# Probabilities of three attention heads turned by 32-partition VectorE transposes instead of TensorE's identity matmuls

### Which function is being tuned?

```python
x = x + gnn(layernorm(x), edge_index, ...)
# gnn, per head h:
alpha = einsum("ehc,ehc->eh", q[dst], k[src]) / sqrt(512)
ex = exp(alpha - segment_max(alpha, dst)[dst])
attn = ex / segment_sum(ex, dst)[dst]
agg = segment_sum(attn[:, :, None] * v[src], dst)
x_attn = agg.reshape(n, 4 * 512) + x @ Wskip + bskip
h = x_attn @ Wlin + blin + x_attn[:, :512]
# then: layer norm, residual, and a gated MLP on a few columns
```

### What was edited?

In the first three heads VectorE turns the probabilities: sixteen transposes per tile, each of 32 partitions and ten blocks of 32 columns, place the blocks into a new SBUF tile `whole`. One half of them comes at the end of a tile's own round, the other in the next round between the maximum and the product with the counts. ScalarE's high part and VectorE's remainder are then taken from `whole`, in two halves of 640 columns instead of groups of 512, 512 and 256. TensorE signals the outputs after each half, since `pT` has one buffer. VectorE takes the low parts of the side matmuls after the product instead of before it. The tiles of probabilities are padded to 1280 columns, and tT's ring shrinks from six tiles to five, for which the first side job moves from round 1 to round 2. The fourth head keeps its transposes on TensorE.

```diff
@@ -42,11 +42,15 @@
 ET = E // ER
 KC = D // P
 T_GROUPS = [(0, 4), (4, 4), (8, 2)]
-T_SLOT = [2, 3, 4, 5, 0, 1, 2, 3, 4, 5]
-T_SLOTS = 6
+T_SLOT = [1, 2, 3, 4, 0, 1, 2, 3, 0, 1]
+T_SLOTS = 5
 T_COLS = [(0, 512), (512, 512), (1024, N - 1024)]
 NS = -(-N // P)
 XW = NS * P
+Q = 4
+QR = P // Q
+HALVES = [(0, NS // 2), (NS // 2, NS)]
+PE_TURNED = 2 * NT * (H - 1)
 LAST_ROWS = N - (NS - 1) * P
 SPARE = 2 * ER
 RESULTS = 3
@@ -257,7 +261,8 @@
         pT = put("pT", [P, 2, NS, P], F32R)
         y = put("y", [P, 2, NS, D], F32R)
         maskb = put("maskb", [P, N], BF16)
-        prob = [put(f"prob{i}", [P, N], F32) for i in range(2)]
+        prob = [put(f"prob{i}", [P, XW], F32) for i in range(2)]
+        whole = put("whole", [P, NS, P], F32)
         assert at[0] <= nc.sbuf_usable_end, at[0] - nc.sbuf_usable_end
...
@@ -373,7 +379,7 @@
-        t_jobs = {1: [(1, 0), (1, 1)], 3: [(1, 2), (1, 3)], 5: [(2, 0)], 7: [(2, 1)]}
+        t_jobs = {2: [(1, 0), (1, 1)], 3: [(1, 2), (1, 3)], 5: [(2, 0)], 7: [(2, 1)]}
         next_jobs = {NT: [(0, 0), (0, 1)], NT + 1: [(0, 2), (0, 3)]}
@@ -420,6 +426,10 @@
         def t_bank(local, g, j):
             return ps_r[:, local % 2, T_GROUPS[g][1] * P * j:T_GROUPS[g][1] * P * j + T_COLS[g][1]]
+
+        def at_prob(last, d):
+
+            return prob[d % 2][0:R, 0:N]
         def g0_row(h):
             return g0[:, bass.ds(h, 1), :].rearrange("p h k -> p (h k)")
@@ -726,14 +736,21 @@
                                                bias=g0_now[:, c:c + 1])
                 ins.then_inc(rot_hi, 1)
-            def pt_high(h, d, groups):
+            def pt_high(d, groups):
                 for j in groups:
                     a, w = PT_GROUPS[j]
-                    m = 3 * (NT * h + d) + j
-                    act.wait_ge(pt_done, m + 1)
+                    act.wait_ge(pt_done, 3 * d + j + 1)
                     nc.scalar.activation(pT[:, 0, a:a + w, 0:R],
                                          ps_t[:, (3 * d + j) % 2, 0:w * R].rearrange("p (k r) -> p k r", k=w),
                                          ACT.Copy).then_inc(pt_hi, 1)
+
+            def whole_high(h, d):
+
+                act.wait_ge(turned, NT * h + d + 1)
+                for g, (a, b) in enumerate(HALVES):
+                    act.wait_ge(out_ps, 2 * (NT * h + d) + g + 1)
+                    nc.scalar.activation(pT[:, 0, a:b, :],
+                                         whole[:, a:b, :], ACT.Copy).then_inc(pt_hi, 1)
             def h_squares(t):
@@ -782,13 +799,13 @@
                         z_squares(d - 4)
                     if last and 0 <= d - 5 < NT:
                         feat_copy(d - 5)
-                    if 0 <= d - 2 < NT:
-                        pt_high(h, d - 2, [2])
+                    if last and 0 <= d - 2 < NT:
+                        pt_high(d - 2, [2])
                     if last and 0 <= d - 3 < NT:
                         h_squares(d - 3)
                     if d < NT:
                         act.wait_ge(nbias_ready, n + 1)
-                        nc.scalar.activation(prob[d % 2][0:R, :], prob[d % 2][0:R, :], ACT.Exp, scale=SCALE,
+                        nc.scalar.activation(at_prob(last, d), at_prob(last, d), ACT.Exp, scale=SCALE,
                                              bias=nbias[0:R, d:d + 1]).then_inc(exp_done, 1)
                         if not (last and d == NT - 1):
                             act.wait_ge(top_ready, n + 2)
@@ -801,8 +818,10 @@
                         rotating_hi(h, fill[last, "y", NT - 2 + d], "y", NT - 2 + d)
                     if last and 0 <= d - 4 < NT:
                         scale_rows(d - 4)
-                    if 0 <= d - 1 < NT:
-                        pt_high(h, d - 1, [0, 1])
+                    if last and 0 <= d - 1 < NT:
+                        pt_high(d - 1, [0, 1])
+                    if not last and 0 <= d - 1 < NT:
+                        whole_high(h, d - 1)
             with act.Fori(0, H - 1) as h:
                 head(h, False)
@@ -1067,20 +1086,40 @@
                         op0=ALU.add, op1=ALU.subtract)
                 ins.then_inc(rot_free, 1)
-            def pt_low(h, d, groups):
+            def pt_low(d, groups):
                 for j in groups:
                     a, w = PT_GROUPS[j]
-                    m = 3 * (NT * h + d) + j
-                    dve.wait_ge(pt_hi, m + 1)
+                    dve.wait_ge(pt_hi, PE_TURNED + 3 * d + j + 1)
                     nc.vector.tensor_tensor(pT[:, 1, a:a + w, 0:R],
                                             ps_t[:, (3 * d + j) % 2, 0:w * R].rearrange("p (k r) -> p k r", k=w),
                                             pT[:, 0, a:a + w, 0:R].bitcast(F32),
                                             ALU.subtract).then_inc(pt_free, 1)
+            def turn(h, d, half):
+
+                if not half:
+                    dve.wait_ge(pt_free, 2 * (NT * h + d) + 1)
+                blocks = prob[d % 2][:].rearrange("p (k r b) -> p r k b", r=Q, b=QR)
+                for r in (2 * half, 2 * half + 1):
+                    for q in range(Q):
+                        ins = nc.vector.transpose(whole[QR * r:QR * r + QR, :, QR * q:QR * q + QR],
+                                                  blocks[QR * q:QR * q + QR, r])
+                if half:
+                    ins.then_inc(turned, 1)
+
+            def whole_low(h, d):
+
+                for g, (a, b) in enumerate(HALVES):
+                    dve.wait_ge(pt_hi, 2 * (NT * h + d) + g + 1)
+                    nc.vector.tensor_tensor(pT[:, 1, a:b, :],
+                                            whole[:, a:b, :],
+                                            pT[:, 0, a:b, :].bitcast(F32),
+                                            ALU.subtract).then_inc(pt_free, 1)
+
             def add_out(h, d, last):
                 n = NT * h + d
-                dve.wait_ge(out_ps, n + 1)
+                dve.wait_ge(out_ps, len(HALVES) * (n + 2))
                 dve.wait_ge(zinv_ready, n + 1)
                 total_out = {"accum_out": stats[0:R, d, 0:1]} if last else {}
                 nc.vector.scalar_tensor_tensor(out=acc[0:R, d, :], in0=ps_o[0:R, :], scalar=zinv[0:R, d:d + 1],
@@ -1175,13 +1214,15 @@
             for c in range(KC):
                 rotating_lo(0, c - KC, "t", (0, c, 0))
+            for i in range(2):
+                link(nc.vector.memset(prob[i][:, N:XW], 0.0))
             def head(h, last):
                 for t in range(NT - 2):
                     rotating_lo(h, t, "y", t, last)
                 for d in range(NT + 5 if last else NT + 2):
                     n = NT * h + d
-                    if 0 <= d - 2 < NT:
-                        pt_low(h, d - 2, [2])
+                    if last and 0 <= d - 2 < NT:
+                        pt_low(d - 2, [2])
                     if last and 0 <= d - 3 < NT:
                         centre(d - 3)
                     if last and 0 <= d - 4 < NT:
@@ -1203,12 +1244,12 @@
                                                 SCALE, ALU.subtract, ALU.mult).then_inc(nbias_ready, 1)
                     if last and 0 <= d - 5 < NT:
                         results(d - 5)
-                    for local, g, half in side_fills(last, d):
-                        rotating_lo(h, local, "t", (g, half, h if g else h + 1), last)
+                    if not last and 0 <= d - 1 < NT:
+                        turn(h, d - 1, 1)
                     if d < NT:
                         dve.wait_ge(exp_done, n + 1)
-                        nc.vector.tensor_tensor_reduce(prob[d % 2][0:R, :], prob[d % 2][0:R, :],
+                        nc.vector.tensor_tensor_reduce(at_prob(last, d), at_prob(last, d),
                                                        count[0:R, d, 0:N], 1.0, 0.0, ALU.mult, ALU.add,
                                                        zsum[0:R, d:d + 1]).then_inc(prob_ready, 1)
                         dve.wait_ge(prob_ready, n + 1)
@@ -1217,14 +1258,20 @@
                                                 ALU.max).then_inc(zcl_ready, 1)
                         dve.wait_ge(zcl_ready, n + 1)
                         nc.vector.reciprocal(zinv[0:R, d:d + 1], zcl[0:R, d:d + 1]).then_inc(zinv_ready, 1)
+                    for local, g, half in side_fills(last, d):
+                        rotating_lo(h, local, "t", (g, half, h if g else h + 1), last)
                     if d < 2:
                         rotating_lo(h, fill[last, "y", NT - 2 + d], "y", NT - 2 + d, last)
                     if last and 0 <= d - 3 < NT:
                         residual(d - 3)
                     if 2 <= d < NT + 2:
                         add_out(h, d - 2, last)
-                    if 0 <= d - 1 < NT:
-                        pt_low(h, d - 1, [0, 1])
+                    if last and 0 <= d - 1 < NT:
+                        pt_low(d - 1, [0, 1])
+                    if not last and 0 <= d - 1 < NT:
+                        whole_low(h, d - 1)
```

(32 more changed lines are left out.)

### Where does the old version spend its time?

How to read it: one execution, slowest core, us unless ns; L and a number is a source line. 1 busy time by engine, 2 the same in 40 slices (tenths; PEclk the granted TensorE clock), 3 DMA queues, 4 the chain that set the end, 5 groups by cost and what they waited for, 6 DMA issues and landing times.

```text
span 1081.9 us, 13730 instructions
## 1 busy us (share of the span) xinstructions
PE 1041.7 (96%) x5213; PEld 852.2 (79%) x5213; DVE 543.3 (50%) x1349; ACT 334.7 (31%) x529; POOL 89.7 (8%) x256
## 2 busy tenths in 40 slices
PE   7999999999999999999999999999999999999993
PEld 5777777778888888888888888888888888877872
DVE  6998996532443443234434422443443235557676
ACT  4445644111332232122223211322222123334342
POOL 2120201000000000000000000000000000324244
PEclk9999999999999999999999999999999999999996
DMA  9745644300200020002002000200020001010110
GB/s 323 262 181 192 248 162 146 157 1 1 78 1 1 1 79 1 1 1 79 1 1 78 1 2 1 78 1 1 1 78 1 1 1 44 30 30 21 39 37 37
DMA packets 14972, 64.75 MB, mean 60 GB/s; under 512 B 1840, under 2 KB 2218, under 8 KB 11580
## 3 DMA queue, kind: packets, MB, share of 16 engines
q1 hardware_dynamic: 10300, 47.07, 12.5%
q0 software_dynamic: 4608, 16.78, 3.9%
HBM read 44.51 MB, written 19.34 MB: 59 GB/s over the span
## 4 chain that ended last, share of the span: by engine, by line
PE 78%; DVE 8%; issue 7%; ACT 3%; DMA 3%; POOL 1%; SPq 0%; DVEq 0%; ACTq 0%
PE ps_o L1239 9%; PE ps_o L1241 9%; PE ps_o L1240 9%; PE ps_r L1239 7%; PE ps_r L1240 7%; PE ps_r L1241 7%; PE ps_s L1241 7%; PE ps_s L1239 7%; PE ps_s L1240 6%; PE ps_t L1455 4%; PE ps_t L1239 1%; PE ps_t L1241 1%; PE ps_t L1240 1%; DVE onehot_src L836 1%; DMA early<-in_Wv 1%
## 5 line engine op out<-in xcount | busy, mean ns | idle before, releaser
L1239 PE MATMUL ps_s<-xT_hi,tT 128*128 128x512 f32 (+1 forms) x480 | 174.5, 364 | 0.0
L1241 PE MATMUL ps_s<-xT_hi,tT 128*128 128x512 f32 (+1 forms) x480 | 169.4, 353 | 0.0
L1240 PE MATMUL ps_s<-xT_lo,tT 128*128 128x512 f32 (+1 forms) x480 | 169.0, 352 | 0.0
L1239 PE MATMUL ps_o<-y,pT 128*128 128x512 f32 x400 | 156.5, 391 | 0.0
L1241 PE MATMUL ps_o<-y,pT 128*128 128x512 f32 x400 | 156.1, 390 | 0.0
L1240 PE MATMUL ps_o<-y,pT 128*128 128x512 f32 x400 | 155.9, 390 | 0.0
L734 ACT ACTIVATE pT<-ps_t 128x512 fp32r<-128x512 f32 (+1 forms) x120 | 58.8, 525 | 221.9 <-PE ps_t L1455 221.9
L791 ACT ACTIVATE prob<-prob,nbias 128x1250 f32<-128x1250 f32 x40 | 53.7, 1342 | 236.2 <-DVE nbias L1202 236.2
L1194 DVE CUSTOM_DVE_ANT_0 prob<-ps_s,maskb 128x1250 f32<-128x1250 f32 x40 | 58.2, 1455 | 118.4 <-issue 118.3
L1075 DVE TENSOR_TENSOR pT<-ps_t,pT 128x512 fp32r<-128x512 f32 (+1 forms) x120 | 68.5, 598 | 87.1 <-ACT pT L734 87.1
L1241 PEld LDWEIGHTS ps_s<-xT_hi,tT 128*128 128x128 f32 x480 | 90.8, 189 | 13.5
(11 more groups left out here) (241 smaller groups left out, 1728.4 us busy)
## 6 DMA issues: line engine op xcount, KB each, us to landing
products<-prod_parts POOLq DMA_DIRECT2D x32, 512.0 KB, 3.9
gbuf<-products SPq DMA_DIRECT2D x4, 2048.0 KB, 7.7
mbuf<-products SPq DMA_DIRECT2D x4, 2048.0 KB, 7.9
stage<-in_Wskip SPq DMA_DIRECT2D x4, 1024.0 KB, 5.7
stage<-in_Wq SPq DMA_DIRECT2D x3, 1024.0 KB, 10.0
stage<-in_Wk SPq DMA_DIRECT2D x3, 1024.0 KB, 6.6
stage<-in_Wv SPq DMA_DIRECT2D x3, 1024.0 KB, 4.7
stage<-in_Wlin SPq DMA_DIRECT2D x3, 1024.0 KB, 5.2
```

The source lines that it names most:

```text
L1239: nc.tensor.matmul(out_, a[0], b[0], start=start, stop=False)
L1240: nc.tensor.matmul(out_, a[0], b[1], start=False, stop=False)
L1241: return nc.tensor.matmul(out_, a[1], b[0], start=False, stop=stop)
```

### How fast was the old version?

| | before |
|---|---|
| median of 3 runs | 1084.77 us (1083.4 to 1086.65) |
| the profiled execution, its own time | 1083.65 us |
| its span | 1081.9 us |
| mean granted TensorE clock | 0.988 |
| busy: TensorE, VectorE, ScalarE, GpSimd | 1041.7, 543.3, 334.7, 89.7 us |
| share of the chain that ended last: TensorE, VectorE | 78%, 8% |

### What was predicted before the run?

TensorE was taken to bound the kernel where the change acts, busy 201.3 of 203 us. 1084.8 us less 33 for removed transposes plus 4 given back by VectorE-bound tiles made about 1055 us, range 1044 to 1085.

### Faster or slower?

New time over old: 0.9676, so faster.

| | before | after |
|---|---|---|
| median of 4 runs | 1085.06 us | 1050.13 us (1048.26 to 1051.03) |
| ratio, 95% interval | | 0.9676 [0.9656, 0.9696] |
| span of the profiled execution | 1081.9 us | 1046.5 us |
| busy: TensorE, VectorE, ScalarE | 1041.7, 543.3, 334.7 us | 1006.8, 778.5, 332.8 us |
| share of the chain: TensorE, VectorE | 78%, 8% | 59%, 30% |

The account below looks back on a forecast made before the run.

Parts of the forecast that it names:

- Removed: 1.1 us of TensorE per tile, 33 us in all.: TensorE, first three heads: ten transposes per tile leave the path, 1.1 us per tile, 33 us over 30 tiles.
- Added: sixteen VectorE transposes at about 0.49 us, 7.8 us per tile.: VectorE, each tile: sixteen transposes of 320 columns, about 0.49 us each by subtraction times, 7.8 us of turning.
- The strongest way to a slower kernel: VectorE transposes at two cycles per element, some 0.83 us: round 19.4 us, kernel near 1155 us; chance of slower 0.13.
- VectorE's round of 14.0 us against TensorE's 13.7 binds four or five tiles of a head and gives back 4 us.: Tiles without side matmuls: VectorE binds four or five per head by some 0.3 us, about 4 us in three heads.
- The moved side jobs hold up nothing.: Moved side jobs, like ScalarE's copies and the ring of five, should hold up nothing; no time was added for them.
- the sum: Whole kernel: 1084.8 less 33 removed plus 4 given back is about 1055 us.

### Why was the prediction right?

The main cause of the 34.9 us is TensorE's time: it sets the length of the first three heads, and the 300 identity matmuls taken from it cost 35 us. With these matmuls put back, unused, into the changed kernel, it took 1077.96 us instead of 1050.13 us, and a head 202.1 us instead of 192.85. With three quarters of VectorE's turning left out, a head took 190.4 us, all of it matmuls. The difference of 11.7 us per head is the price of ten tiles.

- *Removed: 1.1 us of TensorE per tile, 33 us in all.* Right, a little small: 1.17 us per tile, 35.1 us. Eight transposes take 0.79 us and the matmul behind them 0.08 us more, as read beforehand; two take 0.14 us with about as much for the restart (starts at 592.89, 593.03 and 593.34 us in TensorE's timeline of the kernel with the matmuls put back). These steps add up to 1.1 us; where the rest, under 0.1 us, goes isn't resolved:

```profile
592.66 0.39 PE L1288 MATMUL ps_s<-xT_hi,tT 128*128 128x512 f32 x1
592.89 0.38 PE L1514 MATMUL ps_t<-ident,prob 128*128 128x128 f32 x2
593.03 0.48 PE L1286 MATMUL ps_s<-xT_hi,tT 128*128 128x512 f32 x1
593.34 0.40 PE L1287 MATMUL ps_s<-xT_lo,tT 128*128 128x512 f32 x1
```

- *Added: sixteen VectorE transposes at about 0.49 us, 7.8 us per tile.* Right, a little small: 503 ns each, sixteen in 8.25 us. The price was read between subtractions of 256 and 512 columns, which took 424 and 685 ns: 1.02 ns per column, so 489 ns for 320. A 32-partition transpose costs about what such a subtraction of its width would. The strongest way to a slower kernel, two cycles per element at some 0.83 us, did not come. The Trainium skill, "Vector Engine (DVE) Microarchitecture Reference", section 3.8, has a transpose sustain one element per cycle per lane; 503 ns for 320 columns agrees with it as far as one size can show, if a subtraction passes one column per cycle.

- *VectorE's round of 14.0 us against TensorE's 13.7 binds four or five tiles of a head and gives back 4 us.* Right that VectorE's longer rounds give time back, wrong in how much and by what path. The rounds came out as 14.55 and 13.6 us, and 2.5 us per head came back (192.85 less 190.4), about 7 us in all. But no matmul waited for the turned probabilities. TensorE waited only for low parts of tT, which VectorE takes behind its turning, and only where VectorE was late. What follows are records of the changed kernel's VectorE timeline, at the start of each tile's round (start us, us; in brackets the idle time before):

```profile
518.23 0.06 DVE L1234 MEMSET total<- 1x1 f32 x1 [0.47 <-PE ps_s L1288]
...
532.78 0.06 DVE L1234 MEMSET total<- 1x1 f32 x1
...
548.09 0.06 DVE L1234 MEMSET total<- 1x1 f32 x1
...
562.65 0.06 DVE L1234 MEMSET total<- 1x1 f32 x1
...
578.75 0.06 DVE L1234 MEMSET total<- 1x1 f32 x1 [0.93 <-PE ps_s L1288]
...
593.29 0.06 DVE L1234 MEMSET total<- 1x1 f32 x1
```

A round without side matmuls takes VectorE 14.55 us (518.23 to 532.78, 548.09 to 562.65, 578.75 to 593.29), in which TensorE does the same tile in 13.6 us, from the first matmul of one tile's outputs to that of the next in the changed kernel's timeline of TensorE:

```profile
578.53 0.40 PE L1286 MATMUL ps_o<-y,pT 128*128 128x512 f32 x1
...
592.12 0.40 PE L1286 MATMUL ps_o<-y,pT 128*128 128x512 f32 x1
```

So VectorE falls behind by 0.95 us in such a round, and what that costs depends on the next one. The lag of the round from 518.23 us cost nothing: the next round has 2.7 us of side matmuls, VectorE has made up its lag at 548.09 us, and a tile's outputs, which need the turned probabilities, come two rounds behind its scores. The lag of the round from 548.09 us did cost: the low part in the round after it came at 571.55 us, and the next scores, for which TensorE was ready at 571.12 us, waited for it. VectorE, then TensorE:

```profile
570.74 0.81 DVE L1083 SCALAR_TENSOR_TENSOR tT<-ps_r,g,tT 128x226 fp32r<-128x226 f32 x2
```

```profile
571.60 0.50 PE L1286 MATMUL ps_s<-xT_hi,tT 128*128 128x512 f32 x1 [0.48 <-DVE tT L1083]
```

The wait of 0.48 us is shorter than the lag: by these numbers, without the lag the low part would have been in time. The third such round, from 578.75 us, leads to the wait under the next point. The step that failed was to take the time lost as the difference of the rounds, 0.3 us for each tile, instead of following the lag to what waits for it.

- *The moved side jobs hold up nothing.* Wrong: both waits are for low parts of side jobs, which the change puts behind the product on VectorE. In the round behind the last tile VectorE turns both halves of it in a row, and only then takes the low parts of two side jobs, for whose bank TensorE waits. VectorE and TensorE there, from their timelines, after:

```profile
603.70 8.25 DVE L1105 STREAM_TRANSPOSE whole<-prob 32x320 f32<-32x320 f32 x16
611.98 0.75 DVE L1083 SCALAR_TENSOR_TENSOR tT<-ps_r,g,tT 128x512 fp32r<-128x512 f32 x1
```

```profile
612.79 0.50 PE L1286 MATMUL ps_r<-xT_hi,gbuf 128*128 128x512 f32 x1 [1.45 <-DVE tT L1083]
```

Two things make up these 1.45 us. VectorE came late into the last tile's round, at 593.29 us, 0.95 us behind TensorE's pace (578.75 and 13.59 make 592.34); and the low parts stand behind the whole turning. The wait went in two ways. With these two low parts taken before the second half of the turning, and nothing else moved, the kernel took 1043.69 us, a head was 1.7 us shorter, and only the 0.48 us of the scores remained. With VectorE's order kept, in the kernel with the identity matmuls put back, both waits were gone: there TensorE's rounds are longer than VectorE's 14.55 us, and VectorE waits for it at the starts of the tiles, 14.8 us apart:

```profile
597.44 0.06 DVE L1234 MEMSET total<- 1x1 f32 x1 [1.63 <-PE ps_s L1288]
...
612.22 0.06 DVE L1234 MEMSET total<- 1x1 f32 x1 [0.27 <-PE ps_s L1288]
```

VectorE's share of the chain that ended last says the same: 30% in the changed kernel, 7% in that one.

- *Not foreseen:* before, TensorE also waited in each head for VectorE, 1.0 us for `pT` ahead of a transpose and 0.7 us for tT, and a head was 2.1 us longer than with the matmuls put back into the changed kernel (204.24 and 202.1). The 6.4 us in three heads, of which the trace names 5.1 as waits, went too and nearly cancelled the 7 us given back. That the sum, 30 us against a measured 35, came out near is in this part luck. Some of it belongs to the ring and the moved side job: alone in the kernel before they gave 1080.88 us, 0.37% less, and there the wait for tT was gone as well. Why the fourth head is 2.1 us shorter with these alone, and only 0.3 us after the whole change, was not followed up.

For the three heads that makes 35.1 us removed and 6.4 us of old waits, less 7.3 us given back: 34.2 us. These are differences of the same four head lengths and so must add up. What checks them from outside are the matmuls' steps, 1.1 us per tile, and the waits that the trace names: 5.1 us before, and 5.7 us after.

### What carries over to other kernels?

Where one engine is busy all the time, price what leaves it by the distance between its neighbours' starts, not by the instruction's duration (0.10 us against 0.27 us for these transposes), and price what arrives elsewhere by a pass of the same width. An engine whose round is longer than that of the bottleneck costs nothing as long as its lag is made up before anything that it delivers is needed, so follow the lag from round to round instead of comparing one round with another. Then look at the short jobs queued behind the new long one, for they pass its lag on: here TensorE never waited for what the transposes made, but twice in a head for a low part of some 0.8 us that was queued behind them.

### What did the runs show of the hardware?

- Sixteen VectorE transposes of 32 partitions and ten blocks turn a tile of 128 by 1280 float32 values in 8.25 us, also into other partitions than they read (503 ns each, the next starts after 515 ns).
- TensorE's cost of such a tile is 1.17 us for ten identity matmuls, in two places; 0.16 us of that are two times 0.08 us by which the matmul of 512 columns behind the transposes takes longer to the next one (0.31 instead of 0.23 us).
- Eight identity matmuls in a row held TensorE for 0.79 us in the kernel before, where VectorE was busy for 74 of 203 us, and with them put back, where it was busy for 153 of 202 us; VectorE's transposes took 503 ns with and without them.
